# Stage-three and stage-four bases as separate 64-column GpSimd sums, the drive in one VectorE instruction, recovery terms in other VectorE slots

## What was changed

- GpSimd: `both_bases` (two 128-column sums) becomes 64-column sums, `base_d` and `base_q` for stage three and for stage four; three run after the remainder of stage one, the fourth after that of stage two, behind `zh`. The addition into `outb` moves from stage two to stage three.
- The drive: before, ScalarE scaled the state (`hw`) and GpSimd added `xbw`; now one VectorE instruction between `cube(2)` and `advance(2)` does both.
- Recovery term zero moves from stage three ahead of `tanh_rest(1)`, term one from behind `cube(2)` to ahead of `tanh_rest(2)`; `advance(2)` no longer waits for `pacc_ready[1]`.
- ScalarE: `pacc_p` moves to stage one, the q0 share of stage four to stage two. The first step is ordered somewhat differently.

```diff
...
@@ -222,20 +220,15 @@
             pool.wait_ge(g0_h1, 1)
             pool.tensor_tensor(h2[:, :], h_of(0), h1[:, :], ALU.subtract).then_inc(g0_h2, 1)
 
-            def both_bases(i):
-
-                pool.wait_ge(sp0_ready, 2 * i)
-                if i == 1:
-                    pool.wait_ge(g0_drive, 1)
-                else:
-                    pool.wait_ge(drive_ready, i - 1)
-                    pool.wait_ge(t2_ready[0], i)
-                twice = drive[:, :].rearrange("p (a w) -> p a w", a=1).broadcast_to([P, 2, W])
-                pool.tensor_tensor(base_d[:, :].rearrange("p (a w) -> p a w", a=2),
-                                   sp0[:, :].rearrange("p (a w) -> p a w", a=2), twice, ALU.add).then_inc(base_d_ready, 1)
-                pool.wait_ge(sq0_ready, 2 * i)
-                pool.wait_ge(base_d_ready, i)
-                pool.tensor_tensor(base_q[:, :], sq0[:, :], base_d[:, :], ALU.add).then_inc(base_q_ready, 1)
+            def base_with_drive(s, i):
+                pool.wait_ge(sp0_ready[s], i)
+                pool.wait_ge(drive_ready, i)
+                pool.tensor_tensor(base_d[s][:, :], sp0[s][:, :], drive[:, :], ALU.add).then_inc(base_d_ready[s], 1)
+
+            def base_with_q0(s, i):
+                pool.wait_ge(base_d_ready[s], i)
+                pool.wait_ge(sq0_ready[s], i)
+                pool.tensor_tensor(base_q[s][:, :], sq0[s][:, :], base_d[s][:, :], ALU.add).then_inc(base_q_ready[s], 1)
 
             def kept_share(i):
                 pool.wait_ge(z_ready, i)
@@ -245,18 +238,24 @@
                 pool.wait_ge(h1_ready, i)
                 pool.tensor_tensor(h2[:, :], h_of(i), h1[:, :], ALU.subtract).then_inc(h2_ready, 1)
 
-            def add_drive(i):
-                pool.wait_ge(hw_ready, i)
-                pool.wait_ge(xbw_ready, 2 * max(1, i // 2))
-                pool.tensor_tensor(drive[:, :], hw[:, :], xbw[:, at(i)], ALU.add).then_inc(drive_ready, 1)
-
             def body(i, last_gru=False, last=False):
                 first = i == 1
-                both_bases(i)
+
+                pool.wait_ge(t2_ready[0], i)
+                base_with_drive(2, i)
+                base_with_drive(3, i)
+                base_with_q0(2, i)
 
                 pool.wait_ge(t2_ready[1], i)
                 if not (first or last):
                     kept_share(i)
+                base_with_q0(3, i)
+
+                pool.wait_ge(t2_ready[2], i)
+                if first:
+                    kept_share(i)
+                elif not (last_gru or last):
+                    state_rest(i)
                 if last:
                     pool.wait_ge(y_ready, T // 2)
                     pool.tensor_tensor(outb[:, at(T - 2)], outb[:, at(T - 2)], hist_q[:, at(T - 2)], ALU.add).then_inc(out_ready, 1)
@@ -266,17 +265,9 @@
                     pool.wait_ge(y_ready, c + 1)
                     pool.tensor_tensor(two(outb, c), two(outb, c), two(hist_q, c), ALU.add).then_inc(out_ready, 1)
 
-                if not first:
-                    pool.wait_ge(t2_ready[2], i)
-                    if not last_gru:
-                        state_rest(i)
-                    add_drive(i)
-
                 pool.wait_ge(t2_ready[3], i)
                 if first:
-                    kept_share(i)
                     state_rest(i)
-                    add_drive(i)
                 if i % 2 == 1:
                     c = (i - 1) // 2
                     pool.wait_ge(h_ready, i)
@@ -454,10 +445,10 @@
                 act.activation(out_, point, ACT.Square, scale=(STEP[s] / 3) ** 0.5).then_inc(sq_ready[s], 1)
 
             def share_of_p0(s):
-                affine(sp0[:, at(s - 2)], p0[:, :], BASE_OF_P0[s]).then_inc(sp0_ready, 1)
+                affine(sp0[s][:, :], p0[:, :], BASE_OF_P0[s]).then_inc(sp0_ready[s], 1)
 
             def share_of_q0(s, i):
-                affine(sq0[:, at(s - 2)], q0(i), BASE_OF_Q[s][0]).then_inc(sq0_ready, 1)
+                affine(sq0[s][:, :], q0(i), BASE_OF_Q[s][0]).then_inc(sq0_ready[s], 1)
 
             def reset_gate(i):
                 act.wait_ge(rh_ready, i)
@@ -475,11 +466,12 @@
                 act.wait_ge(npre_ready, i)
                 act.activation(n[:, :], npre[:, :], ACT.Tanh, scale=1.0 / WSCALE).then_inc(n_ready, 1)
 
-            def split_and_scale_h(i, split):
+            def split_h(i):
                 act.wait_ge(h_ready, i)
-                if split:
-                    affine(h1[:, :], h_of(i), 1.0).then_inc(h1_ready, 1)
-                affine(hw[:, :], h_of(i), WSCALE).then_inc(hw_ready, 1)
+                affine(h1[:, :], h_of(i), 1.0).then_inc(h1_ready, 1)
+
+            def recovery_kept():
+                affine(pacc_p[:, :], p0[:, :], P_OF_P0).then_inc(pacc_p_ready, 1)
 
             act.wait_ge(picks, 1)
             act.activation(tr[:, 0:B], pick_both[:, :], ACT.Tanh).then_inc(tables, 1)
...
@@ -532,12 +524,12 @@
                     share_of_p0(3)
                     act.wait_ge(q_ready[0], i - 1)
                     square(0, q0(i), sq_first)
-                    for s in (2, 3):
-                        share_of_q0(s, i)
+                    share_of_q0(2, i)
                     if not last:
                         if i == 2:
                             reset_gate(i)
                         update_gate(i)
+                        recovery_kept()
                         update_share(i)
 
                 act.wait_ge(q_ready[1], i)
@@ -547,18 +539,17 @@
                     reset_gate(i)
                 elif not last:
                     candidate(i)
-                if not last:
-                    affine(pacc_p[:, :], p0[:, :], P_OF_P0).then_inc(pacc_p_ready, 1)
+                share_of_q0(3, i)
 
                 act.wait_ge(q_ready[2], i)
                 tanh(2, q2)
                 square(2, q2, sq[:, :])
                 if first:
+                    candidate(i)
                     update_gate(i)
-                    candidate(i)
                     update_share(i)
-                elif not last:
-                    split_and_scale_h(i, split=not last_gru)
+                elif not (last_gru or last):
+                    split_h(i)
                 if not last:
                     if first:
                         act.wait_ge(ld_x, 16)
@@ -572,7 +563,7 @@
                 tanh(3, q3)
                 square(3, q3, sq[:, :])
                 if first:
-                    split_and_scale_h(i, split=True)
+                    split_h(i)
                 elif not (last_gru or last):
                     reset_gate(i + 1)
                 if not last:
@@ -595,10 +586,9 @@
                 dve.wait_ge(q_ready[s], i)
                 stt(cub[:, :], square, SELF[s], point, ALU.subtract, ALU.mult).then_inc(cub_ready[s], 1)
 
-            def advance(s, i, dst, dst_ready, read_last=None):
-
+            def advance(s, i, dst, dst_ready):
                 dve.wait_ge(c_ready[s], i)
-                dve.wait_ge(read_last or cub_ready[s], i)
+                dve.wait_ge(cub_ready[s], i)
                 stt(dst, ps_c[s][:, 0:W], STEP[s] / WSCALE, cub[:, :], op1=ALU.subtract).then_inc(dst_ready, 1)
 
             dve.wait_ge(ld_state, 16)
...
@@ -667,6 +657,11 @@
                 dve.wait_ge(nzb_ready, i)
                 dve.tensor_tensor(h_of(i), zh[:, :], nzb[:, :], ALU.subtract).then_inc(h_ready, 1)
 
+            def add_drive(i):
+                dve.wait_ge(h_ready, i)
+                dve.wait_ge(xbw_ready, 2 * max(1, i // 2))
+                stt(drive[:, :], h_of(i), WSCALE, xbw[:, at(i)]).then_inc(drive_ready, 1)
+
             def recovery(r, i, point, before, before_ready, dst, dst_ready):
                 dve.wait_ge(before_ready, i)
                 stt(dst, point, P_OF_Q[r], before, ALU.mult, ALU.add).then_inc(dst_ready, 1)
@@ -676,7 +671,7 @@
 
 
                 if not first:
-                    dve.wait_ge(drive_ready, i - 1)
+                    dve.wait_ge(drive_ready, i)
                     dve.wait_ge(p0_ready, i - 1)
                     stt(ps_first[:, 0:W], p0[:, :], BASE_OF_P0[0], drive[:, :]).then_inc(seed_ready[0], 1)
                     dve.wait_ge(qraw_ready, i - 1)
@@ -697,47 +692,52 @@
 
                 if not (first or last):
                     candidate_point(i)
+                if not last:
+                    recovery(0, i, q0(i), pacc_p[:, :], pacc_p_ready, pacc[0][:, :], pacc_ready[0])
                 tanh_rest(1, i)
                 cube(1, i, sq[:, :], q1)
-                dve.wait_ge(base_q_ready, i)
-                stt(ps_first[:, 0:W], q1, BASE_OF_Q[2][1], base_q[:, at(0)]).then_inc(seed_ready[2], 1)
-                if not (first or last):
+                dve.wait_ge(base_q_ready[2], i)
+                stt(ps_first[:, 0:W], q1, BASE_OF_Q[2][1], base_q[2][:, :]).then_inc(seed_ready[2], 1)
+                if first:
+                    reset_times_candidate(i)
+                elif not last:
                     new_share(i)
```

(50 more changed lines are left out.)

## The program it belongs to

```python
def cell(h, x):                      # GRU
    r = sigmoid(i_r + h_r); z = sigmoid(i_z + h_z)
    n = tanh(i_n + r * h_n)
    return (1.0 - z) * n + z * h
# x = x + h over all steps; then, with drive = x[t]:
def _derivative(q, p, drive, coupling, bias):
    dq = q - q**3 / 3.0 - p + drive + tanh(q) @ coupling.T + bias
    dp = EPSILON * (q + ALPHA - BETA * p)
    return dq, dp
# four stages: at q; q + DT/2 dq1; q + DT/2 dq2; q + DT dq3 (p likewise)
q_next = clip(q + DT / 6 * (dq1 + 2 * dq2 + 2 * dq3 + dq4), -20, 20)
p_next = clip(p + DT / 6 * (dp1 + 2 * dp2 + 2 * dp3 + dp4), -20, 20)
# output: x + q over all steps
```

## Baseline

| | before |
|---|---|
| time, median of 3 runs | 176.65 us (175.82 to 177.68) |
| profiled execution | 176.03 us, span 174.2 us |
| busy: PE / DVE / ACT / POOL | 82% / 88% / 67% / 48% |
| mean granted TensorE clock | 0.637 of full speed |

### One profiled run, no edit

The page is one execution under the profiler, slowest core; times in us unless marked ns, Lnnn a source line. Parts: engine busy times, 40 slices in busy tenths (PEclk is TensorE's granted clock), DMA queues, the critical chain, the costliest instruction groups (busy, mean ns, idle before and its releaser), DMA issues.

```text
span 174.2 us, 10777 instructions
## 1 busy us (share of the span) xinstructions
PE 143.1 (82%) x4100; PEld 126.7 (73%) x4100; DVE 153.6 (88%) x909; ACT 116.8 (67%) x662; POOL 84.2 (48%) x219
## 2 busy tenths in 40 slices
PE   0088799989999998999899899989998998999642
PEld 0077687878787887888778787878787887888532
DVE  2787799989999999999999899989989999999974
ACT  6685567676777766676776767676767766676640
POOL 5732445555454545555545445555454545555440
PEclk9999999975555556755555555585555556755555
DMA  3870000000010000000000000000000000000000
GB/s 92 300 284 0 8 4 19 6 20 4 4 23 4 15 4 21 4 19 6 8 19 4 17 4 19 6 21 4 4 19 8 19 4 23 0 19 4 6 15 15
DMA packets 5722, 4.65 MB, mean 27 GB/s; under 512 B 4772, under 2 KB 4900, under 8 KB 5672
## 3 DMA queue, kind: packets, MB, share of 16 engines
q1 hardware_dynamic: 5672, 3.98, 7.6%
HBM read 2.93 MB, written 1.05 MB: 23 GB/s over the span
## 4 chain that ended last, share of the span: by engine, by line
DVE 45%; ACT 30%; issue 14%; PE 4%; DMA 3%; SPq 2%; DVEq 1%; POOL 1%; POOLq 0%; ACTq 0%
ACT t L451 11%; ACT sp L441 6%; DVE cub L587 6%; DVE ps_q_odd L587 5%; DVE nzb L587 5%; ACT sq L441 5%; DVE hist_h L668 5%; DVE pacc L587 5%; DVE ps_q_even L587 5%; ACT z L441 4%; DVE t L591 3%; DVE base L587 3%; DMA whh<-whh_dram 3%; DVE ps_c_first L587 3%; DVE p L738 2%
## 5 line engine op out<-in xcount | busy, mean ns | idle before, releaser
L297 PE MATMUL ps_c_first<-t,cp 128*128 128x32 bf16 (+1 forms) x768 | 35.8, 190 | 11.5 <-ACT t L451 10.6
L297 PE MATMUL ps_c_other<-t,cp 128*128 128x32 bf16 (+1 forms) x768 | 38.6, 189 | 6.9 <-ACT t L451 3.2
L297 PEld LDWEIGHTS ps_c_first<-t,cp 128*128 128x128 f16 x768 | 28.8, 105 | 17.8 <-ACT t L451 14.1
L297 PEld LDWEIGHTS ps_c_other<-t,cp 128*128 128x128 f16 x768 | 29.2, 105 | 16.3 <-ACT t L451 9.4
L591 DVE TENSOR_TENSOR t<-t 128x64 f16<-128x64 f32 x128 | 33.2, 259 | 7.5 <-ACT t L451 6.2
L234 POOL TENSOR_TENSOR base_d<-sp,drive 128x128 f32<-128x128 f32 x32 | 14.7, 458 | 26.1 <-DVE t L591 26.1
L441 ACT ACTIVATE sp<-p 128x64 f32<-128x64 f32 x64 | 15.7, 247 | 13.4 <-DVE p L738 13.4
L297 PE MATMUL ps_r<-xhl,wih 128*128 128x32 f16 x384 | 15.4, 186 | 8.7 <-DVE wih L587 8.6
L451 ACT ACTIVATE t<-ps_q_odd 128x64 f32<-128x64 f32 x64 | 14.3, 224 | 12.0 <-DVE ps_q_odd L587 10.4
L297 PE MATMUL ps_r<-h,whh 128*128 128x32 f16 x384 | 20.4, 188 | 1.2 <-ACT h L441 0.9
L451 ACT ACTIVATE t<-ps_q_even 128x64 f32<-128x64 f32 x32 | 7.2, 224 | 21.1 <-DVE ps_q_even L587 21.1
(11 more groups left out here) (102 smaller groups left out, 410.6 us busy)
## 6 DMA issues: line engine op xcount, KB each, us to landing
out_dram<-outb SPq DMA_DIRECT2D x15, 64.0 KB, 1.9
x<-x_dram SPq DMA_DIRECT2D x1, 896.0 KB, 7.6
wih<-wih_dram SPq DMA_DIRECT2D x2, 384.0 KB, 3.4
whh<-whh_dram SPq DMA_DIRECT2D x2, 384.0 KB, 5.4
coup<-coup_dram SPq DMA_DIRECT2D x1, 256.0 KB, 5.9
x<-x_dram SPq DMA_DIRECT2D x1, 128.0 KB, 2.3
out_dram<-outb SPq DMA_DIRECT2D x2, 32.0 KB, 1.5
cond<-cond_dram SPq DMA_DIRECT2D x1, 32.0 KB, 1.7
```

The lines of the kernel that those rows point to most:

```text
L297: return pe.matmul(ps[:, half * B : (half + 1) * B], w[:, k, tile * P : (tile + 1) * P], mov, start=start, stop=True, skip_group_check=True)
```

## Timing with the edit

Change in run time: -4.0%.

| | before | changed |
|---|---|---|
| time, median | 176.24 us (175.71 to 177.68, 4 runs) | 169.55 us (169.26 to 169.58, 4 runs) |
| ratio, with 95% interval | | 0.9604 (0.9543 to 0.9666) |
| span of the profiled execution | 174.2 us | 167.8 us |
| busy: PE / DVE / ACT / POOL | 82% / 88% / 67% / 48% | 82% / 93% / 67% / 50% |

6.7 us faster. The stages can be measured off the trace: the time from one VectorE advance (the start of q1, q2, q3, qraw) to the next, averaged over steps 3 to 30; the first step is listed apart, as q1 of step one to q1 of step two.

The account below looks back on a forecast made before the run. The prediction took one dependence loop through VectorE, ScalarE and TensorE as the bound; 0.10 us in stage two plus 0.04 us in stage three, 0.14 us over 30 steps, is 4.2 us: 176.65 to 172.5 us, range 169.8 to 176.0.

Parts of the forecast that it names:

- the mechanism: Stage two, tanh remainder t: GpSimd's 128-column base_q holds VectorE out of SBUF; 64-column sums gain at most 0.17 us a step.
- the give-backs: Stages two and three: moved recovery term zero, earlier nzb and the drive sum meet GpSimd sums, leaving 0.10 and 0.04 us.
- two terms that it sized too low: Net gains per step: 0.10 us in stage two at t, 0.04 us in stage three at the advance to q3.
- a term sized at 0.04 us: Stage three, advance to q3: a 0.10 us wait goes, less the drive sum in its slot and TensorE not far behind.
- The give-back in stage two: Recovery term zero ahead of t can meet the new sums and nzb moves up; 0.07 us taken off, 0.10 us counted.
- The path to slower: Recovery zero, nzb, hist_h, drive stretched about 0.08 us each; 0.1 of 0.24 us reaches the loop, nothing gained at t: 179.65 us.

## Afterwards

### Why the prediction was wrong: the mechanism held, the first step was left out and the give-backs were sized too large

The kernel went from 176.24 to 169.55 us; 172.5 us was forecast, with a range from 169.8 us, so the time fell 0.25 us outside it. The direction and the mechanism were right; the sum was too small by a term that it left out and by two terms that it sized too low.

**The main cause.** Most of the gain is the end of a hold: a 128-column GpSimd sum ran while VectorE came to the tanh remainder of stage two, which took 0.40 instead of 0.22 us. With the sums split in the kernel before, and only the addition into outb moved beside that, the time was 171.49 us, 4.9 us of gain; with the 128-column sums put back into the changed kernel it was 173.04 us, 3.5 us of loss. An unrelated 128-column sum laid over the same instruction took it to 0.49 us and the kernel to 177.51 us (one run). The prediction had this mechanism. It put the gain in stage two at no more than 0.17 us a step, took off 0.07 us for what the recovery term now ahead of t and an earlier nzb would give back, and counted 0.10 us. The split alone gave 0.133 us in that stage and the give-back was 0.012 us: 0.121 us.

**The term left out: the first step.** The sum counted 30 steady steps and gave the reordered first step nothing. It was the longest of all, 6.81 us from its q1 to the next, with 0.47 us in which VectorE waited for the drive. VectorE, and then GpSimd, in the first step of the kernel before:

```profile
18.79 0.23 DVE L668 TENSOR_TENSOR hist_h<-zh,nzb 128x64 f32<-128x64 f32 x1
19.31 0.23 DVE L587 SCALAR_TENSOR_TENSOR qraw<-ps_c_other,cub 128x64 f32<-128x64 f32 x1 [0.29 <-issue]
20.00 0.47 DVE L587 SCALAR_TENSOR_TENSOR ps_c_first<-p,drive 128x64 f32<-128x64 f32 x1 [0.47 <-POOL drive L251]
```

```profile
19.65 0.32 POOL L251 TENSOR_TENSOR drive<-hw,xbw 128x64 f32<-128x64 f32 x1
```

The state (`hist_h`) was formed last in the step, 4.17 us after its q1, and everything behind it queued. In the changed kernel it is formed 2.96 us after q1, and the first step takes 5.56 us. With only the first step reordered it took 5.88 us and the kernel 175.29 us, 1.05 us less than before: with that term in the sum, the same range would have reached 168.75 us and held the result. The rest of the first step's 1.25 us comes from the sums: with the 128-column ones back in the changed kernel it took 5.90 us. The drive has no part in it: with the drive back on two engines it took 5.53 us.

**Stage three: a term sized at 0.04 us gave 0.068 us.** The forecast took the end of a 0.10 us wait, less 0.06 us for the drive sum in its place and for TensorE close behind. Both halves were right in kind. With the recovery terms moved alone (and no wait for term one at the advance to q3) the stage lost 0.113 us and the kernel 3.3 us. The drive sum in the free slot, held to 0.35 us by GpSimd's h remainder, gives back 0.045 us (1.141 to 1.186 us); with the drive taken out of that slot again, the stage fell to 1.133 us. TensorE did not keep the stage from losing 0.113 us.

**The give-back in stage two was there, and small.** The recovery term ahead of t is held to 0.34 us on average, and t starts 0.554 us after q1 in place of 0.522 us with the split alone; the stage takes 1.183 us in place of 1.171 us.

**The parts don't add up.** Split, recovery terms and first step are worth 4.85, 3.29 and 1.05 us alone, 9.2 us added up, and 6.7 us in the change. The two holds (0.045 and 0.012 us a step) are about as large as 1.7 of the 2.5 us lost; the remaining 0.8 us is not pinned to an instruction. The loss isn't tied to where the drive stands: with the drive put back the whole was 6.7 us too, and there stage four lost 0.063 us against the kernel before.

**The drive in one VectorE instruction brought nothing.** With it put back on ScalarE and GpSimd the kernel took 169.58 us. Stage three gets shorter (1.133 us), and stage four longer (1.210 instead of 1.129 us), mostly on the steps in which GpSimd's addition into outb then starts late enough to hold the remainder of stage four (1.256 us, against 1.163 us on the others).

**The path to slower** needed 0.24 us a step of new stretch in VectorE instructions beside GpSimd's, 0.1 us of it on the loop, and nothing gained at t. The stretch came nearly as large: recovery term zero and the drive grew by about 0.13 us each. nzb stayed at 0.29 us, and `hist_h`, which was on that list, fell from 0.27 to 0.23 us on average, since the addition into outb no longer runs beside it. Of the new 0.26 us, 0.057 us reached the stages, while of the 0.28 us that the unrelated sum put onto t, which TensorE and then q2 wait for, 0.27 us did.

In numbers: 0.194 us a step in place of 0.14 us is 1.6 us over 30 steps, the first step 1.25 us in the profiled executions, and the median before was 0.4 us below the 176.65 us that the sum started from. That makes 3.3 us against the miss of 2.95 us; the start-up, 0.6 us longer in the changed kernel's profile, has the other sign.

### What to carry to other kernels

Where VectorE and GpSimd both read SBUF, look for a VectorE instruction with two SBUF inputs that is longer than its like in another stage, and for the GpSimd instruction that runs beside it; shorten or shift that one until it ends where the VectorE instruction on the loop begins, and let the hold fall on one that nobody waits for. Put into the sum every step that the diff orders differently: here the first step's order alone was 1.05 us of a gain of 6.7 us. When several such moves are made at once, don't add up what each gave alone: here 9.2 us became 6.7 us, in part because instructions that moved met other GpSimd instructions.

### What the runs showed of the hardware

**The hold ends at a fixed time after GpSimd's start.** The record of a held VectorE instruction is longer and shows no idle time. If it takes its usual time once it really starts, then how much it is longer gives its true start, and that comes out alike wherever in the GpSimd instruction it arrived. Against the start of the GpSimd instruction beside it:

| kernel | GpSimd, columns | VectorE, took / usual | true start after GpSimd's |
|---|---|---|---|
| before | base_q, 128 | t, 0.40 / 0.22 | 80.49 - 80.17 = 0.32 us |
| one more sum | spare, 128 | t, 0.49 / 0.22 | 81.39 - 81.08 = 0.31 us |
| changed, 128-column sums back | base_q, 128 | pacc, 0.51 / 0.22 | 50.63 - 50.32 = 0.31 us |
| changed, drive back | outb, 128 | t, 0.32 / 0.22 | 84.65 - 84.33 = 0.32 us |
| before | zh, 64 | nzb, 0.29 / 0.21 | 80.97 - 80.79 = 0.18 us |
| changed | base_q, 64 | pacc, 0.37 / 0.22 | 82.39 - 82.21 = 0.18 us |
| changed | h, 64 | drive, 0.35 / 0.22 | 84.19 - 84.02 = 0.17 us |

The first four arrived 0.02 to 0.22 us behind GpSimd's start. Beyond 30 us into the profile, the true start of t in the kernel before is 0.31 to 0.32 us after base_q's (26 steps), and that of the drive in the changed kernel 0.16 to 0.17 us after h's (25 steps). So GpSimd lets go 0.13 to 0.14 us before its recorded end, at either width. The Trainium skill ("SBUF — State Buffer", sections "Who interferes with whom" and "Summary: rules for kernel authors") says that the two engines share a port pair under an exclusive lock, that the one that starts first keeps it for the whole instruction, and that VectorE takes part with two SBUF inputs. This case's traces agree: every held instruction has two SBUF inputs, and with the 128-column sums back in the changed kernel the recovery term was not held where it came first by 0.02 us (0.22 us), while the GpSimd sum grew from 0.46 to 0.51 us. Where the sum came first, it was the other way round; VectorE and then GpSimd in such a step of that kernel:

```profile
50.34 0.51 DVE L576 SCALAR_TENSOR_TENSOR pacc<-hist_q,pacc_p 128x64 f32<-128x64 f32 x1
50.78 0.21 DVE L580 TENSOR_TENSOR t<-t 128x64 f16<-128x64 f32 x1
```

```profile
50.32 0.46 POOL L231 TENSOR_TENSOR base_q<-sq,base_d 128x128 f32<-128x128 f32 x1
```

In place of "the whole instruction" the traces show 0.31 to 0.32 of 0.46 us and 0.17 to 0.19 of 0.31 to 0.32 us, by the recorded ends.

**An instruction with a PSUM input isn't held.** VectorE in the changed kernel beside base_d (81.66 to 82.25):

```profile
81.78 0.21 DVE L578 SCALAR_TENSOR_TENSOR rh<-tr,ps_h 128x64 f32<-128x64 f32 x1
...
81.97 0.23 DVE L578 SCALAR_TENSOR_TENSOR ps_q_odd<-ps_c_first,cub 128x64 f32<-128x64 f32 x1
```

Both read one operand from PSUM and take what they take elsewhere. The closest pair stands beside the h remainder: the drive, with two SBUF inputs, started 0.04 us after it in the changed kernel and took 0.35 us; in the kernel before, the recovery term that reads q1 from PSUM also started 0.04 us after it (82.03 against 81.99) and took 0.22 us. In this kernel, that makes the stretch of VectorE's PSUM instructions in stage one a free place for GpSimd. The change puts the two base_d sums there; the base_q behind them meets recovery term zero.
